# Routing logits taken from the output projection and from x instead of from the normalised rows, and the state update moved ahead of a shift

**Profile.** How to read it: one execution, slowest core, us unless ns; L and a number is a source line. 1 busy time by engine, 2 the same in 40 slices (tenths; PEclk the granted TensorE clock), 3 DMA queues, 4 the chain that set the end, 5 groups by cost and what they waited for, 6 DMA issues and landing times. The chain is left out here.

```text
span 875.2 us, 16853 instructions
## 1 busy us (share of the span) xinstructions
PE 751.5 (86%) x5410; PEld 659.7 (75%) x5410; DVE 555.9 (64%) x1385; ACT 340.8 (39%) x703; POOL 547.8 (63%) x638
## 2 busy tenths in 40 slices
PE   4799699989898999996207999999999999999970
PEld 3587588878787887875106999999999999999870
DVE  7367477777777777775234757575757566664461
ACT  4243334444444444442022434343434333344392
POOL 3446466676666667764323676767767676767676
PEclk9799899999999999997557999999999999999985
DMA  7314212222212222210032323435253434322742
GB/s 234 118 35 76 86 49 51 48 48 47 39 47 36 48 48 48 37 32 26 12 91 109 117 53 73 121 49 139 43 134 46 138 48 138 49 46 47 223 191 83
DMA packets 46930, 67.91 MB, mean 78 GB/s; under 512 B 7710, under 2 KB 38174, under 8 KB 44704
## 3 DMA queue, kind: packets, MB, share of 16 engines
q1 hardware_dynamic: 32928, 49.40, 19.4%
q0 software_dynamic: 13952, 17.88, 11.7%
HBM read 45.05 MB, written 22.23 MB: 77 GB/s over the span
## 5 line engine op out<-in xcount | busy, mean ns | idle before, releaser
L936 ACT ACTIVATE hidden<-ps_h,b_all 128x512 f32<-128x512 f32 x128 | 88.0, 687 | 182.7 <-PE ps_h L987 154.0
L985 PE MATMUL ps_out<-w_hi,h_hi 128*128 128x256 f32 x512 | 145.1, 283 | 0.9 <-DVE h_lo L1072 0.9
L987 PE MATMUL ps_out<-w_hi,h_lo 128*128 128x256 f32 x512 | 145.5, 284 | 0.0
L986 PE MATMUL ps_out<-w_lo,h_hi 128*128 128x256 f32 x512 | 145.3, 284 | 0.0
L1219 POOL DMA_INDIRECT acc_rows<-rows_out,acc_at_u x56 | 94.8, 1694 | 46.1 <-POOL rows_out L1216 38.1
L1070 DVE CAST h_hi<-hidden 128x512 fp32r<-128x512 f32 x112 | 54.8, 489 | 105.4 <-ACT hidden L936 104.9
L1072 DVE TENSOR_TENSOR h_lo<-hidden,h_hi 128x512 fp32r<-128x512 f32 x128 | 91.9, 718 | 27.7 <-ACT hidden L936 23.8
L985 PE MATMUL ps_h<-xg_hi,w_hi 128*128 128x512 f32 x256 | 104.4, 408 | 5.1 <-ACT hidden L936 4.4
L1216 POOL TENSOR_SCALAR rows_out<-rows_out,share_u 128x256 f32<-128x256 f32 x56 | 85.7, 1531 | 29.7 <-DVE rows_out L1178 29.7
L985 PEld LDWEIGHTS ps_out<-w_hi,h_hi 128*128 128x128 f32 x512 | 98.2, 192 | 7.2 <-DVE h_lo L1072 1.9
L986 PE MATMUL ps_h<-xg_lo,w_hi 128*128 128x512 f32 x256 | 102.5, 400 | 0.0
(11 more groups left out here) (173 smaller groups left out, 1804.4 us busy)
## 6 DMA issues: line engine op xcount, KB each, us to landing
landing<-in_w1T SPq DMA_DIRECT2D x8, 1024.0 KB, 4.9
landing<-in_w SPq DMA_DIRECT2D x8, 1024.0 KB, 6.9
xt_raw<-in_xT SPq DMA_DIRECT2D x32, 128.0 KB, 5.7
x_tok<-in_xk SPq DMA_DIRECT2D x32, 128.0 KB, 5.6
acc_rows<-x SPq DMA_DIRECT2D x32, 128.0 KB, 1.8
x_rows<-x SPq DMA_DIRECT2D x32, 128.0 KB, 5.3
acc_all<-acc_rows SPq DMA_DIRECT2D x8, 512.0 KB, 8.5
out<-acc_all SPq DMA_DIRECT2D x8, 512.0 KB, 2.6
```

The lines of the kernel that those rows point to most:

```text
L936: act.activation(hidden[:, k % 2, :], ps_h[k % 2][:, :], ACT.Relu, bias=bias).then_inc(s["relu_done"], 1)
L985: pe.matmul(out_, a_hi, b_hi, start=first, stop=False, skip_group_check=True)
L986: pe.matmul(out_, a_hi, b_lo, start=False, stop=False, skip_group_check=True)
L987: return pe.matmul(out_, a_lo, b_hi, start=False, stop=last, skip_group_check=True)
```

**Timings so far.**

| | before |
|---|---|
| time, median of 3 | 876.0 us |
| profiled execution: its time, its span | 877.33 us, 875.2 us |
| PE busy | 751.5 us (86%) |
| DVE busy | 555.9 us (64%) |
| ACT busy | 340.8 us (39%) |
| POOL busy | 547.8 us (63%) |
| PE busy in 200 to 250 us, 250 to 300 us | 46.19, 46.98 us |
| PE clock granted, 100 to 400 us | 1.00 |
| PE idle before its scores at 33.24 us, behind ACT's qk_t | 4.69 us |
| PE busy in 400 to 420, 420 to 440 us | 13.32, 2.08 us |

**Reference program.**

```python
# first layer: retention over T=512 tokens, 8 heads, for 8 sequences, D=256
qkv = x @ w_qkv.T; q, k = xpos(q, k)
retention = einsum(q, k) * 32**-0.5 * decay_mask
out = einsum(retention, v)                      # per head, then normalised per head
y = silu(x @ w_gated.T) * normed @ w_proj.T
x = layernorm(x + y)                            # called x1 in the kernel
# second layer: mixture of 8 experts, top 2 with places counted in order
logits = x @ gate_w.T                           # N=4096 rows, 8 experts
topv, topi = top_k(softmax(logits), 2)
gates = topv / sum(topv)
loc = running count of rows per expert          # valid while under cap = 1024
x = layernorm(x + sum of gates * expert(x))     # relu(x @ fc1.T + b1) @ fc2.T + b2
```

**Patch.** The output projection gets eight more columns, w_proj.T times the centred gate, and a product of x with the centred gate is added to the same eight columns; the centred gate, and its product with w_proj, are made once in the first two steps (through a matmul for the mean, eight transposes of w_proj, and two copies). The two transposes of x1, the copy of them and the logit product of m3 go. The two best experts are found in step n+2, beside the layernorm's statistics, from ps_y, and the spread of the two is multiplied by the layernorm's factor. In VectorE's order the state update comes before zshift. Since the product with x in step n+2 reads the split of x, the split of the next sequence's chunk is made two steps later on ScalarE and two steps later on GpSimd than before.

```diff
-        wp_hi, wp_lo = (sb(f"wp_{x}", [P, VD // P, D], F32R) for x in ("hi", "lo"))
+        wp_hi, wp_lo = (sb(f"wp_{x}", [P, VD // P, D + E], F32R) for x in ("hi", "lo"))
         w_raw = raw[:, 0:KD * W3].rearrange("p (k n) -> p k n", k=KD)
         wp_raw = raw[:, KD * W3:KD * W3 + VD * 2].rearrange("p (k n) -> p k n", n=D)
-        gw = sb("gw", [P, KD, 96])
+        gw = sb("gw", [P, KD, E])
+        gw_mid = sb("gw_mid", [P, KD, E])
+        gx_hi, gx_lo = (sb(f"gx_{x}", [P, KD, E], F32R) for x in ("hi", "lo"))
+        mean_of = sb("mean_of", [P, P])
...
-        x1_t = sb("x1_t", [P, KD, P])
-        logit = sb("logit", [P, E])
         best = sb("best", [P, 8])
         besti = sb("besti", [P, 8], U32)
         limit = sb("limit", [P, TOPK * E])
-        hot = sb("hot", [P, TOPK * E], BF16)
+        hot = sb("hot", [P, 2, TOPK * E], BF16)
...
             def split_x(m):
                 act.wait_ge(xt_in[m.c], (m.b + 1) * 16)
-                need(act, s["g_done"], m.n - NC + 1)
+                need(act, s["y_done"], m.n - NC + 1)
                 act.activation(xt_hi[:, m.c], xt_raw[:, m.c], ACT.Copy).then_inc(s["xhi_done"], 1)
...
+            def proj_out(k):
+                act.wait_ge(s["wpt_done"], k + 1)
+                act.activation(wp_rows[:, k, :], ps_y[:, :], ACT.Copy).then_inc(s["wpt_out"], 1)
...
-                m = Chunk(b, c, 3)
-                if m.live:
-                    act.wait_ge(s["xt_done"], m.n + 1)
-                    need(act, s["l_done"], m.n)
-                    act.activation(x1_t[:, :, :].rearrange("p k t -> p (k t)"), ps_y[:, 0:D], ACT.Copy)\
-                       .then_inc(s["x1t_out"], 1)
...
+                        act.wait_ge(s["gw_centred"], 1)
+                        act.activation(gx_hi[:, :, :], gw_mid[:, :, :], ACT.Copy).then_inc(s["mixed_hi"], 1)
+                        proj_out(0)
+                    if isinstance(m.n, int) and m.n == 1:
+                        proj_out(1)
...
-                m = Chunk(b + 1, c)
-                if m.live and Chunk(b, c).live:
+                m = Chunk(b + 1, c, 2)
+                if m.live and Chunk(b, c, 2).live:
                     split_x(m)
...
+                if isinstance(m.n, int) and m.n == 1:
+                    act.wait_ge(s["gp_done"], 1)
+                    act.activation(wp_hi[:, :, D:D + E], ps_y[:, 0:4 * E].rearrange("p (k e) -> p k e", e=E), ACT.Copy)\
+                       .then_inc(s["mixed_hi"], 1)
...
+            def turn_proj(k):
+                pe.wait_ge(w_in[3], 16)
+                for i in range(VD // P):
+                    o = pe.transpose(ps_y[:, P * i:P * i + P], wp_raw[:, i, P * k:P * k + P], ident)
+                o.then_inc(s["wpt_done"], 1)
...
+                    if isinstance(m0.n, int) and m0.n == 1:
+                        pe.wait_ge(s["wpt_out"], 1)
+                        turn_proj(1)
...
-                if m3.live:
-                    pe.wait_ge(s["x1_done"], m3.n + 1)
-                    pe.wait_ge(s["z_done"], m3.n + 1)
-                    need(pe, s["logit_out"], m3.n)
-                    for k in range(KD):
-                        o = pe.transpose(ps_y[:, P * k:P * k + P], x1[:, m3.par, P * k:P * k + P], ident)
-                    o.then_inc(s["xt_done"], 1)
...
-                if m3.live:
-
-                    pe.wait_ge(s["x1t_out"], m3.n + 1)
-                    for k in range(KD):
-                        o = pe.matmul(ps_y[:, 256:352], x1_t[:, k, :], gw[:, k, :], start=k == 0, stop=k == KD - 1)
-                    o.then_inc(s["l_done"], 1)
...
+                        for k in range(KD):
+                            o = pe.matmul(ps_y[:, 480:480 + E], mean_of[:, :], gw[:, k, :], start=k == 0, stop=k == KD - 1)
+                        o.then_inc(s["gm_done"], 1)
...
-                    pe.matmul(ps_qk[:, 0:16], before_b[:, :], hot[:, :], start=True, stop=True)
-                    pe.matmul(ps_qk[:, 16:32], ones_b[:, :], hot[:, :], start=True, stop=True).then_inc(s["c_done"], 1)
+                    pe.matmul(ps_qk[:, 0:16], before_b[:, :], hot[:, m3.par, :], start=True, stop=True)
+                    pe.matmul(ps_qk[:, 16:32], ones_b[:, :], hot[:, m3.par, :], start=True, stop=True).then_inc(s["c_done"], 1)
                 if m2.live:
                     pe.wait_ge(s["glo_done"], m2.n + 1)
-                    need(pe, s["logit_out"], m2.n)
-                    need(pe, s["x1t_out"], m2.n)
+                    need(pe, s["z_done"], m2.n)
+                    need(pe, s["besti_done"], m2.n)
                     weights_ready(m2, 3)
+                    if isinstance(m2.n, int) and m2.n == 0:
+                        pe.wait_ge(s["mixed_hi"], 2)
+                        pe.wait_ge(s["mixed_lo"], 2)
                     for k in range(VD // P):
-                        o = three(ps_y[:, 0:D], gt_hi[:, k, :], gt_lo[:, k, :], wp_hi[:, k, :], wp_lo[:, k, :],
-                                  k == VD // P - 1, k == 0)
+                        three(ps_y[:, 0:D + E], gt_hi[:, k, :], gt_lo[:, k, :], wp_hi[:, k, :], wp_lo[:, k, :],
+                              False, k == 0)
+                    for k in range(KD):
+                        o = three(ps_y[:, D:D + E], xt_hi[:, m2.c, k, :], xt_lo[:, m2.c, k, :], gx_hi[:, k, :],
+                                  gx_lo[:, k, :], k == KD - 1, False)
                     o.then_inc(s["y_done"], 1)
+                if isinstance(m0.n, int) and m0.n == 1:
+                    pe.wait_ge(s["wpt_out"], 2)
+                    for i in range(VD // P):
+                        for k in range(KD):
+                            o = pe.matmul(ps_y[:, E * i:E * i + E], wp_rows[:, k, P * i:P * i + P], gw_mid[:, k, :],
+                                          start=k == 0, stop=k == KD - 1)
+                    o.then_inc(s["gp_done"], 1)
...
+                if isinstance(m0.n, int) and m0.n == 0:
+                    pe.wait_ge(s["gw_centred"], 1)
+                    turn_proj(0)
...
+                    dve.wait_ge(s["gm_done"], 1)
+                    dve.tensor_tensor(gw_mid[:, :, :], gw[:, :, :], ps_y[:, 480:480 + E].unsqueeze(1).to_broadcast([P, KD, E]),
+                                      ALU.subtract).then_inc(s["gw_centred"], 1)
                 if isinstance(m0.n, int) and m0.n == 1:
+                    dve.wait_ge(s["mixed_hi"], 1)
+                    dve.tensor_tensor(gx_lo[:, :, :], gw_mid[:, :, :], gx_hi[:, :, :].bitcast(F32), ALU.subtract)\
+                       .then_inc(s["mixed_lo"], 1)
                     split_x(Chunk(0, 2))
                     split_x(Chunk(0, 3))
+                if isinstance(m0.n, int) and m0.n == 2:
+                    dve.wait_ge(s["mixed_hi"], 2)
+                    dve.tensor_tensor(wp_lo[:, :, D:D + E], ps_y[:, 0:4 * E].rearrange("p (k e) -> p k e", e=E),
+                                      wp_hi[:, :, D:D + E].bitcast(F32), ALU.subtract).then_inc(s["mixed_lo"], 1)
...
-                if m3.live:
-
-                    dve.wait_ge(s["l_done"], m3.n + 1)
-                    dve.tensor_copy(logit[:, :], ps_y[:, 256:256 + E]).then_inc(s["logit_out"], 1)
-                    hold(dve, s["logit_out"], m3.n + 1, v["dve_held"])
-                    dve.max(best[:, :], logit[:, :]).then_inc(s["best_done"], 1)
-                    hold(dve, s["best_done"], m3.n + 1, v["dve_held"])
-                    dve.max_index(besti[:, :], best[:, :], logit[:, :]).then_inc(s["besti_done"], 1)
-                    need(dve, ids_sent[m3.c], m3.b * 32)
-                    dve.tensor_tensor(token[:, m3.c, :, 1], best[:, 0:1].to_broadcast([P, TOPK]),
-                                      best[:, 1:2].to_broadcast([P, TOPK]), ALU.subtract).then_inc(s["spread_set"], 1)
-                    dve.wait_ge(s["besti_done"], m3.n + 1)
-                    need(dve, s["c_done"], m3.n)
-                    dve.tensor_tensor(hot[:, :].rearrange("p (j e) -> p j e", e=E), iota8,
-                                      besti[:, 0:2].unsqueeze(2).to_broadcast([P, 2, E]), ALU.is_equal)\
-                       .then_inc(s["hot_done"], 1)
...
-                if m2.live:
-                    dve.wait_ge(s["zrstd_done"], m2.n + 1)
-                    need(dve, s["x1_done"], m2.n - 1)
-                    dve.scalar_tensor_tensor(zshift[:, m2.par, :], zmean[:, m2.par, 0:1], -1.0, zrstd[:, m2.par, :],
-                                             ALU.mult, ALU.mult).then_inc(s["zshift_done"], 1)
...
                     o.then_inc(s["state_c_done"], 1)
-
+                if m2.live:
+                    dve.max(best[:, :], ps_y[:, D:D + E]).then_inc(s["best_done"], 1)
+                    dve.wait_ge(s["zrstd_done"], m2.n + 1)
+                    need(dve, s["x1_done"], m2.n - 1)
+                    dve.scalar_tensor_tensor(zshift[:, m2.par, :], zmean[:, m2.par, 0:1], -1.0, zrstd[:, m2.par, :],
+                                             ALU.mult, ALU.mult).then_inc(s["zshift_done"], 1)
```

(38 more changed lines are left out.)

**Forecast.** TensorE was taken to bound the kernel, busy 46 to 47 us of every 50. 876 - 15 (state update) - 1.5 (start) - 2 (drain) = 857.5, with 1.5 allowed for VectorE's order: 859 us, between 851 and 868.

**Effect.** The edit cost 7.3% of the run time.

The changed kernel takes 939.2 us (median of four runs, 937.71 to 944.06) against 876.0 us: ratio 1.073, 95% interval 1.0688 to 1.0771. It is 63 us slower, where 859 us was forecast.

The account below looks back on a forecast made before the run.

Parts of the forecast that it names:

- a load that the moved split no longer meets so early: At the start, ScalarE idles 7.62 us for this load and TensorE 4.69 us behind it; 3.5 us expected back.
- The prediction's other side: Longer VectorE block ahead of the rotation, small products at 0.2 us: every chunk gains 0.6 us, 882 us; slower had chance 0.06.
- The state update ahead of zshift: On VectorE, state_c ends earlier, so ps_o waits less: some 0.6 us a chunk, 15 us in all.
- VectorE's tighter order: Argmax and hot come ahead of the next rotation on VectorE, about 0.5 us later than before; 1.5 us allowed.
- about 27 chunks: Number of chunks in which the state update's some 0.6 us was expected to come off the path.
- the 16.5 us: TensorE's waits in 300 us before ps_o, until the state update has read the previous chunk's ps_o.
- probs still gates: Before ps_o, probs still holds TensorE up, so the 15 us gain is not all of the wait.
- The logit path: On TensorE, transposes and logit passes out, some 0.6 us; six small products in, about 0.6 us, and 96 columns, 0.04 us.
- The start: First steps: 3.5 us back from idling for a load, less 2 us of set-up, so 1.5 us gained.
- the drain: End: TensorE no longer waits for x1, its copy and hot before the last output projection, 2 us less.

**Why the prediction was wrong.**

**The cause.** The change moves GpSimd's split of x from a lag of one step to a lag of three, in a ring of four places. The chunk that it splits is then the one that TensorE starts on next, and its low part, xt_lo, is made behind the layernorm's root and q_fade (the queries times their decay) in GpSimd's order, which hang on the output projection of the same step. TensorE has 1.6 us of work left after that projection; the split is ready some 4 us after it. So TensorE waits 2.4 us at the start of 28 of the 32 chunks, 65.7 us in all. The two late splits alone, put into the kernel before, gave 938.4 us and the same 65.7 us of waits. GpSimd's split made one step earlier took the changed kernel from 939.2 to 858.8 us. With the split left in the late step, but put first in GpSimd's order there, the wait was gone too and the kernel took 869.2 us (the head norm's root stands behind the split there and starts 0.72 us later). So the wait comes of the late step and the late place in it together.

**The wait also slows the work.** In the changed kernel the granted clock of TensorE from 100 to 400 us was 0.90, where it was 1.00 in the kernel before: after most of the waits part of the work runs at the lower of the clock's two levels, 1.2 instead of 2.4 GHz. After six of the 28 waits every ps_qk pass took about 0.39 us, and the gate product began 3.2 to 3.9 us after the first of them; after the other 22 it began 4.7 to 6.9 us after it, and there ps_qk passes took 0.63 us, or the retention output 3.57 instead of 2.02 us. With equal instructions TensorE was busy for 782.3 us in the changed kernel and for 747.8 us once the wait was gone: 34.5 us. That is the direction that the Trainium skill gives ("TensorE: Matmul & The Clock Gate", section "What's actually happening"): "the default state is throttled, and activity releases the throttle"; by that rule, the trace agrees.

**The account.** From the scores of the third chunk to those of the last there are 29 steps. They took 12.02 us each before, 14.54 us in the changed kernel and 11.65 us with the earlier split. The change thus lost 2.52 us a step, 73 us; the scores of the third chunk came 3.05 us sooner (45.15 instead of 48.20), and the rest from the last scores to phase two took 47.2 instead of 50.2 us. 73 - 3 - 3 = 67, the measured lengthening of phase one.

**The step that failed.** The prediction read the later split only where it helps, at the start, as "a load that the moved split no longer meets so early", and never asked in the steady state who reads what the moved instruction writes, and when. Two lines of the diff carried the whole outcome. They could have been priced from the timeline of before. There TensorE's ps_qk product began at 198.52, and GpSimd's split of x, behind q_fade, at 200.40, ending at 201.12:

```profile
198.52 0.48 PE L402 MATMUL ps_qk<-w_hi,xt_hi 128*128 128x512 f32 x1
...
200.40 0.72 POOL L715 TENSOR_TENSOR xt_lo<-xt_raw,xt_hi 128x256 fp32r<-128x256 f32 x1
```

With the moved split that product could begin only at the end of this very instruction, 2.6 us later (201.12 - 198.52, an estimate from these two rows); measured were waits of 1.5 to 2.8 us. The split's place in the step was in view, its new reader was not.

**The named way to be slower.** The prediction's other side was the longer VectorE block ahead of the rotation, with small products at 0.2 us each: 882 us. (The 882 doesn't come out of its own terms: 0.6 us in each of 27 chunks on top of 876, less 3.5 for start and drain, is 889.) Neither happened to a price that matters. The small products of x with the centred gate start 0.11 us apart, 0.66 us for six, as estimated. With the late split repaired TensorE waited 2.7 us in 300 us for the rotated sum.

**What was right, and what was luck.** With the late split repaired the kernel takes 858.8 us, where 859 us was predicted. That the two agree so closely is in part luck: the kernel before took 872.9 us in the session of these runs, so the gain is 14.0 us where 17 was forecast. The parts:
- The state update ahead of zshift was said to be worth 15 us, less 1.5 us for VectorE's tighter order. It was worth 9.1 us alone in the kernel before, and 12.3 us beside the new logit path. By the traces a step went from 12.02 to 11.64 us alone, and from 11.99 to 11.65 us beside the new logit path.
- The prediction counted about 27 chunks. The last chunk of each sequence has no state update, so there are 24, and the kernel before shows 20 such waits in phase one, 18.8 us in all. With the reordering alone 8.8 of the 16.5 us between 100 and 400 us stay. The prediction read the chunk in which probs ended 0.59 us before the ps_qk product (387.29 and 387.88); in the reordered kernel it ended 0.19 us before it (238.39 and 238.58), and state_c, 0.37 us behind probs, came last again. In the chunk before, probs ended even later than the product (226.79 against 226.70). That probs still gates, as the prediction said, is what is left of the wait; it kept 8.8 us where a few were expected.
- The logit path was said to be even on TensorE. A step shows it: 12.02 and 11.99 us without the reordering, 11.64 and 11.65 us with it. In time the new path, with the split repaired, gave 4.9 us beside the reordering (863.7 to 858.8 us). With zshift in its old place it can't be told from nothing (872.9 to 871.2 us, ratio 0.998 with an interval that holds 1).
- The start was to give 1.5 us and the drain 2 us. Between the two kernels with the reordering, without and with the new path, the time from the first scores to the third chunk's fell from 26.4 to 24.9 us and the drain from 47.5 to 46.1 us: 1.5 and 1.4 us. Against the kernel before the trace shows more, 2.9 and 4.1 us, but the reordering alone, which touches neither, already differs from it by 1.4 and 2.7 us there. Each is one execution, and in the one of the kernel before a row of the drain ran at the lower clock (the retention output at 399.63, 3.36 instead of 2.02 us).

**What to carry to other kernels.**

When a diff changes the lag of a producer in a ring of buffers, work out for the steady state how many steps lie between its write and the next read: ring size less lag. At one step, the producer's place in its engine's order is on the path, and everything in front of it in that order is too. A stop of TensorE can cost more than its own length, since the clock can fall behind it (here 34.5 us of longer work beside 65.7 us of stops); and a shorter stop that remains may give back little of that.

**What the runs showed of the hardware.**

VectorE's zshift, one element per partition, lasted 0.16 us where GpSimd was idle and 0.68 us beside GpSimd's q_fade. First the idle case, in the kernel before, then the changed kernel with GpSimd's split one step earlier:

```profile
412.44 0.16 DVE L664 SCALAR_TENSOR_TENSOR zshift<-zmean,zrstd 128x1 f32<-128x1 f32 x1 [1.19 <-POOL zrstd L761]
...
200.27 0.74 POOL L796 TENSOR_TENSOR q_fade<-qk_t,fade_q 128x256 f32<-128x256 f32 x1
200.35 0.68 DVE L696 SCALAR_TENSOR_TENSOR zshift<-zmean,zrstd 128x1 f32<-128x1 f32 x1
...
200.96 0.74 POOL L744 TENSOR_TENSOR xt_lo<-xt_raw,xt_hi 128x256 fp32r<-128x256 f32 x1
201.02 0.16 DVE L699 FIND_INDEX8 besti<-best,ps_y 128x8 uint32<-128x8 f32 x1
201.10 0.61 DVE L701 SCALAR_TENSOR_TENSOR token<-best,zrstd 128x2 f32<-128x2 f32 x1
```

zshift ends at 201.03, with q_fade (201.01), and token at 201.71, with xt_lo (201.70); FIND_INDEX8, which reads one of its inputs from PSUM, lasts 0.16 us beside xt_lo. By the Trainium skill ("SBUF — State Buffer", section "SBUF: two separate sides") VectorE and GpSimd share a pair of ports that is "an exclusive lock, not a bandwidth split", and a VectorE instruction with two inputs in SBUF takes it against a GpSimd one that reads SBUF; by that rule, the trace agrees. So the new order doesn't remove the long zshift, it only puts it behind the state update, which reads PSUM.

The clock was granted in uneven stretches under waits of nearly equal length. With the late split moved ahead of q_fade alone (934.4 us) it was 0.81 to 0.96 in the six stretches of 50 us from 100 to 400 us, with waits of 1.9 us a chunk (39.8 / 21); in the changed kernel it was 0.86 to 0.93, with waits of 2.4 us.
